# Norm and projection reordered with longer rings, the close block's residual in four pieces, and one table load in front of its last pass

## The chip, the cores and the metric

One NeuronCore of a Trainium2 chip runs the whole program in one launch. The metric is the device time in microseconds (us) of that core, the median over runs. The engines named here are PE (TensorE: matmuls, with PEld for its weight loads), ACT (ScalarE), DVE (VectorE), POOL (GpSimd) and SP (SyncE, which here only issues DMAs). Each runs its own list of instructions in order, and they wait for each other through semaphores.

## The reference

A vision tower on x of 4 images, 64 channels, 56x56 pixels (so 12544 tokens of 64 channels) runs these steps, each after the one before:

```
h = token mixer(x)                                   # 3x3 unfold, gated
h = LN(h + block(h))                                 # block: h + mamba(LN(h)), then h + MLP(LN(h)), exact gelu
h = LN(h + experts(h))                               # top-1 of 8 experts
h = LN(h + attention(h))                             # 8 heads of 8 channels, qkv = h @ W + b, masked softmax
h = LN(h + ffn(h))                                   # top-511 tokens of an image pass an MLP
```

LN is a layer norm over the 64 channels without gain and bias, (x - mean) / sqrt(var + 1e-5). Inside the block the norms have a gain and a bias. All is float32.

## The kernel before

The program is a row of stages, each a function with its own instruction lists for the five engines. After each stage all engines meet at a barrier (the line of `nc.all_engine_barrier()`, L2345), so a stage that ends earlier lets all that follow start earlier. Tokens are handled in `NU` = 14 units of 448 columns; the two halves of the tokens lie on partitions 0 to 63 and 64 to 127, so a unit is a tile of 128 x 448.

The change touches two stages. Within each engine's list the order is written out by hand; a `Done` counter's `wait(eng, n)` waits for item n, and `wait_free(eng, n, depth)` waits until item n - depth has been consumed, so depth is the length of a ring.

**`close_block`** ends the block. It holds three passes over the 14 units.

- First pass: PE multiplies the scan's output `yz` by `wo` (L1016); DVE adds the residual `h0` (L1121, `h1`); POOL adds `h0` once more for later use (L1153, `hs`); PE centres `h1` (L1023); ACT squares (L1085); PE averages the squares (L1029); ACT takes Ln (L1090) and Exp with scale -0.5 (L1093), which is 1/sqrt(var); DVE multiplies (L1127) and applies gain and bias (L1130, `m2`). `h0` comes by four DMAs that POOL issues (L1149): two halves of the tokens times two halves of the units. SP and ACT issue the weights' DMAs, and after them SP issues `yz`, one DMA for each unit. PE starts when all weights are there (`w_in`) and the first `yz`.
- Second pass: the MLP with Gelu on ACT (L1101).
- Third pass: the layer norm of the sum, with the same helper `normalize` on ACT (square L1085, Ln L1090, Exp L1093), the centring and averaging on PE (L1058, L1064), and the product on DVE (L1140).

ACT holds one table set at a time. The list of the first pass begins with `act.preload_act_table_set("natural_log_exp_and_others")` (L1071). Nothing stands in front of the third pass, and there the build places loads by itself.

**`norm_qkv`** is the layer norm before attention and the projections to q, k and v. Its lists run over a counter n, and each engine works in iteration n on units behind it:

- PE, iteration n: centre unit n (L1478; needs the product of unit n-2, since `ps_cen` has two banks), average the squares of n-1 (L1483), project unit n-3 to q and k (L1491), then to v (L1499, 12 or 16 small matmuls; needs the copies of v of unit n-4, since `ps_v` is a ring of one).
- ACT, iteration n: square n (L1516), Ln and Exp of n-1 (L1521, L1524), scale and bias of q, k of n-3 (L1530, `qk`), its bf16 part (L1535, `firsts`), and the second bf16 part of n-4 (L1539, `seconds`).
- DVE, iteration n: product of n-2 (L1553, `a2_done`), and of n-5 the remainder (L1562, `rests`), the largest magnitude (L1564, `peaks`) and the copies of v (L1571, L1575, `v_done`), then the third bf16 part of n-6 (L1581, `thirds`).
- SP and POOL store the three parts of q and of k (L1444), two DMAs each for a unit; SP also stores v in pieces (L1461), behind units 4, 6, 11 and 13.

`qk` and `rest` are rings of 2, `parts` is a ring of `RP` = 4.

Of the kernel before, what the change touches and what calls it, by code (L numbers as in the profile page):

```python
# [965 lines left out]
def close_block(nc, sems, A):  # L966

    with ExitStack() as ctx:
# [14 lines left out]
        yz_in, h0_in = [m.sem(f"yz_in{i}") for i in range(RY)], [m.sem(f"h0_in{i}") for i in range(2)]  # L983
# [84 lines left out]
        def _(act):  # L1068
# [40 lines left out]
        def _(dve):  # L1109
# [33 lines left out]
        @block.gpsimd  # L1143
        def _(pool):
            hs_done.start(pool)
            for p in range(2):
                for s in range(2):
                    cols = slice(s * HALF_T + p * (HALF_T // 2), s * HALF_T + (p + 1) * (HALF_T // 2))
                    pool.dma_start(h0[C * s:C * s + C, NU // 2 * p:NU // 2 * (p + 1), :].rearrange("c u t -> c (u t)"),  # L1149
                                   A["h0"][:, cols]).then_inc(h0_in[p], 16)  # L1150
# [246 lines left out]
def norm_qkv(nc, sems, A):  # L1397
# [10 lines left out]
    with ExitStack() as ctx:  # L1408
# [7 lines left out]
        qk, rest = m.sb("qk", [2 * C, 2, 2, CH]), m.sb("rest", [2 * C, 2, 2, CH])  # L1416
# [89 lines left out]
        def _(act):  # L1506
# [5 lines left out]
            for n in range(N + 5):  # L1512
# [12 lines left out]
                if 3 <= n < N + 3:  # L1525
                    u = n - 3
                    qk_mm.wait(act, u)
                    rests.wait_free(act, u, 2)
                    act.wait_ge(peaks, max(u - 1, 0))
                    act.activation(qk[:, u % 2, :, :], ps_qk[:, :, 0:CH], ACT.Identity, bias=b[:],  # L1530
                                   scale=sc[:]).then_inc(qks.sem, 1)
# [3 lines left out]
                    act.activation(parts[:, u % RP, :, 0, :], qk[:, u % 2, :, :], ACT.Copy).then_inc(firsts.sem, 1)  # L1535
                if 4 <= n < N + 4:
                    u = n - 4
                    rests.wait(act, u)
                    act.activation(parts[:, u % RP, :, 1, :], rest[:, u % 2, :, :], ACT.Copy).then_inc(seconds.sem, 1)  # L1539

        @block.vector
        def _(dve):
# [2 lines left out]
            dve.wait_ge(w_in, NW)  # L1545
            dve.tensor_tensor(b[:], b[:], sc[:], ALU.mult).then_inc(scaled, 1)
            for n in range(2, N + 6):
                if n < N + 2:
                    u = n - 2
                    i, j = divmod(u, NJ)  # L1550
# [4 lines left out]
                if 5 <= n:  # L1555
                    u = n - 5
                    if u < N:
                        i, j = divmod(u, NJ)
                        firsts.wait(dve, u)
                        seconds.wait_free(dve, u, 2)  # L1560
                        thirds.wait_free(dve, u, 2)
                        dve.tensor_tensor(rest[:, u % 2, :, :], qk[:, u % 2, :, :], parts[:, u % RP, :, 0, :],  # L1562
                                          ALU.subtract).then_inc(rests.sem, 1)
                        dve.tensor_reduce(now[:, u:u + 1], qk[:, u % 2, :, :].rearrange("p s t -> p (s t)"), AX_X, ALU.max,  # L1564
                                          apply_absolute_value=True).then_inc(peaks, 1)
                        v_mm.wait(dve, u)
                        if j == 0:
                            dve.wait_ge(v_filled, 6 * (i + 1))
                        full = [t for t in tiles_of[j] if t < NKT - 1]
                        for s in range(2):  # L1570
                            last = dve.tensor_copy(v[:, i, s, :, full[0]:full[-1] + 1, 0:HD],  # L1571
                                                   ps_v[:, s, 0:C * len(full)].rearrange("p (t h d) -> p h t d", h=HEADS, d=HD))
                        if len(full) < len(tiles_of[j]):
                            at = C * len(full)
                            last = dve.tensor_copy(v[0:last_rows, i, :, :, NKT - 1, 0:HD],  # L1575
                                                   ps_v[0:last_rows, :, at:at + C].rearrange("p s (h d) -> p s h d", h=HEADS))
                        last.then_inc(v_done.sem, 1)
                    if n >= 6:
                        u = n - 6
                        seconds.wait(dve, u)  # L1580
                        dve.tensor_tensor(parts[:, u % RP, :, 2, :], rest[:, u % 2, :, :], parts[:, u % RP, :, 1, :],  # L1581
                                          ALU.subtract).then_inc(thirds.sem, 1)
            dve.wait_ge(peaks, N)
            dve.tensor_reduce(peak[:], now[:], AX_X, ALU.max).then_inc(peaks, 1)
# [888 lines left out]
```

## Time and profile before

| what | before |
|---|---|
| median of 3 runs | 5134.16 us (5122.85 to 5144.6) |
| the profiled execution, own time | 5124.75 us |
| its span, first to last instruction | 5123.0 us |
| mean granted TensorE clock | 0.852 |
| PE, DVE, ACT, POOL busy | 80%, 76%, 60%, 48% |
| `close_block`, first issue to last product | 1879.94 to 2053.27 us |
| `norm_qkv`, first issue to attention's first instruction | 2348.20 to 2502.32 us |

The busy shares are means over stages with different limits; what a change in one stage is worth is read from that stage. Times in rows are microseconds from the first instruction of the span; a duration marked ns is in nanoseconds.
### The profile page before, as it was taken

The page shows a single profiled execution, that of the slowest core. Times are in us where ns is not written, and L with a number is a line of the kernel's source. Part 1 is how long each engine was busy: PE and PEld are TensorE (multiplying, and loading weights), DVE is VectorE, ACT ScalarE, POOL GpSimd, SP SyncE. Part 2 cuts the span into 40 slices and gives each one's busy share as a digit, 9 for nine tenths or more (in the row PEclk, how much of TensorE's full clock was granted, in tenths as well). Part 3 has the DMA queues.
Part 4 walks back from the last instruction along what each step waited for, and adds up shares of the span by engine and source line. Part 5 has one row for each costly group of instructions (what it writes and reads, how often), then busy time and mean ns, then how long its engine had stood idle before and what let it go on. Part 6 is the DMA issues. An engine that isn't in the chain of part 4 may idle for free. (4 is left out here: it accounts for less than half of the span.)

```text
span 5123.0 us, 85726 instructions
## 1 busy us (share of the span) xinstructions
PE 4087.0 (80%) x23932; PEld 1224.0 (24%) x23932; DVE 3869.4 (76%) x4442; ACT 3091.0 (60%) x6227; POOL 2455.4 (48%) x1993
## 2 busy tenths in 40 slices
PE   4957477777777767896389998999999999999877
PEld 1223111111111112343122222222222222222223
DVE  2448799999999962574488888888888888888525
ACT  2457455555555537223248777777777877778744
POOL 0022599999999960000024444444444444444411
PEclk9978666666666668897579999999999999999978
DMA  5346311111111030001501111111111111111011
GB/s 118 87 134 238 96 41 44 44 35 38 44 44 43 29 86 11 11 1 35 131 28 41 43 43 36 31 42 43 42 32 36 43 43 41 31 37 43 14 32 30
DMA packets 159599, 261.11 MB, mean 51 GB/s; under 512 B 56592, under 2 KB 126207, under 8 KB 158655
## 3 DMA queue, kind: packets, MB, share of 16 engines
q1 hardware_dynamic: 131834, 188.88, 13.5%
q0 software_dynamic: 24960, 66.32, 4.2%
q8 instruction: 216, 3.54, 0.3%
q14 instruction: 217, 1.77, 0.1%
q10 hardware_dynamic: 2372, 0.60, 0.1%
HBM read 173.37 MB, written 81.45 MB: 50 GB/s over the span
## 5 line engine op out<-in xcount | busy, mean ns | idle before, releaser
L1872 DVE TENSOR_REDUCE sb_att_pm<-att_ps_m 128x2 f32<-128x784 f32 (+10 forms) x1920 | 1874.7, 1027 | 387.6 <-PE att_ps_m L1831 329.8
L1854 ACT ACTIVATE sb_att_prob<-att_ps_s 128x448 f32<-128x448 f32 (+5 forms) x3744 | 1699.8, 535 | 595.0 <-PE att_ps_s L1802 513.8
L1802 PE MATMUL att_ps_s<-sb_att_qb,sb_att_kb 64*128 64x448 bf16 (+5 forms) x3744 | 926.8, 354 | 138.7 <-ACT sb_att_prob L1854 58.2
L1817 PE MATMUL att_ps_o<-sb_att_prob,sb_att_vh 128*32 128x448 f32 (+5 forms) x7488 | 1002.6, 541 | 0.0
L914 DVE TENSOR_TENSOR_SCAN sb_scan_h<-scan_ps_dt,sb_scan_last,sb_scan_drive 128x448 f32<-128x448 f32 x896 | 963.8, 1131 | 0.4 <-ACT scan_ps_dt L878 0.4
L946 POOL TENSOR_TENSOR sb_scan_ch<-sb_scan_h,sb_scan_mid 128x896 f32<-128x896 f32 x448 | 920.5, 2077 | 0.4
L878 ACT ACTIVATE scan_ps_dt<-scan_ps_dt,sb_scan_a_neg 128x448 f32<-128x448 f32 x896 | 506.7, 604 | 569.2 <-PE scan_ps_dt L852 566.9
L1897 POOL TENSOR_TENSOR sb_att_low<-sb_att_o,sb_att_one 64x448 f32<-64x448 f32 x224 | 208.1, 929 | 1153.3 <-ACT sb_att_o L1861 1153.2
L1831 PE MATMUL att_ps_m<-sb_att_kb,sb_att_qb 64*128 64x392 bf16 (+10 forms) x3840 | 620.9, 352 | 151.1 <-DVE sb_att_pm L1872 82.2
L852 PE MATMUL scan_ps_dt<-sb_scan_dtq,sb_scan_sel 96*128 96x448 bf16 x896 | 353.8, 491 | 223.5 <-DVE sb_scan_h L914 222.7
L1802 PEld LDWEIGHTS att_ps_s<-sb_att_qb,sb_att_kb 64*128 64x128 bf16 x3744 | 276.0, 93 | 987.8 <-ACT sb_att_prob L1854 875.6
L832 PE MATMUL scan_ps_du<-sb_scan_duq,sb_scan_sel 96*128 96x448 bf16 x896 | 355.3, 492 | 117.9 <-DVE sb_scan_drive L902 73.7
L939 POOL TENSOR_TENSOR sb_scan_drive<-sb_scan_dus,sb_scan_mid 128x896 f32<-128x896 f32 x168 | 349.0, 2077 | 53.9 <-ACT sb_scan_dus L872 37.0
L843 PE MATMUL scan_ps_y<-sb_scan_ch,sb_scan_ysel 128*32 128x448 f32 x1792 | 342.8, 853 | 27.6 <-POOL sb_scan_ch L946 26.3
L902 DVE TENSOR_TENSOR sb_scan_drive<-scan_ps_du,sb_scan_mid 128x896 f32<-128x896 f32 x280 | 305.7, 1092 | 34.5 <-PE scan_ps_du L832 20.1
L1831 PEld LDWEIGHTS att_ps_m<-sb_att_kb,sb_att_qb 64*128 64x128 bf16 x3840 | 196.9, 95 | 503.0 <-DVE sb_att_pm L1872 415.0
L1904 POOL TENSOR_TENSOR sb_att_o<-sb_att_o,sb_att_low 32x448 f32<-32x448 f32 x224 | 252.0, 1125 | 26.7 <-POOL sb_att_low L1901 17.9
L1899 POOL TENSOR_TENSOR sb_att_o<-sb_att_o,sb_att_low 64x448 f32<-64x448 f32 x224 | 252.8, 1129 | 17.6
L1817 PEld LDWEIGHTS att_ps_o<-sb_att_prob,sb_att_vh 128*32 128x32 f32 x7488 | 169.0, 109 | 226.4 <-issue 201.6
L1901 POOL TENSOR_TENSOR sb_att_low<-sb_att_o,sb_att_one 32x448 f32<-32x448 f32 x224 | 206.6, 922 | 17.6
L852 PEld LDWEIGHTS scan_ps_dt<-sb_scan_dtq,sb_scan_sel 96*128 96x128 bf16 x896 | 56.2, 105 | 654.4 <-DVE sb_scan_h L914 559.3
L1597 POOL MEMSET sb_qk_v<- 128x72 f32 x4 | 0.7, 242 | 410.2 <-POOLq L2345 410.2
(278 smaller groups left out, 4014.7 us busy)
## 6 DMA issues: line engine op xcount, KB each, us to landing
sb_att_qb<-mid_q_rows SPq DMA_DIRECT2D x768, 49.0 KB
sb_scan_mid<-mid_mamba SPq DMA_DIRECT2D x28, 896.0 KB
mid_mamba<-sb_inp_res POOLq DMA_DIRECT2D x28, 672.0 KB, 6.2
mid_dt_parts<-sb_inp_parts POOLq DMA_DIRECT2D x28, 672.0 KB, 6.8
sb_att_kb<-mid_k_rows SPq DMA_DIRECT2D x128, 147.0 KB
sb_att_kb<-mid_k_rows SPq DMA_DIRECT2D x128, 98.0 KB
sb_scan_dtq<-mid_dt_parts SPq DMA_DIRECT2D x84, 112.0 KB
sb_scan_duq<-mid_dt_parts SPq DMA_DIRECT2D x84, 112.0 KB
```

What stands on the lines that cost most here:

```text
L832: mult = pe.matmul(ps_du[:, e, 0:CH], sel[:, g % 8, :], duq[:, p, g // 8, :], start=True, stop=True)
L843: mult = pe.matmul(ps_y[p][32 * q:32 * q + 32, 0:CH], ysel[:, r, :], ch[:, i % NC, :], start=r == 0, stop=r == 7, tile_position=(0, 32 * q))
L852: pe.matmul(ps_dt[i % NDT][:, 0:CH], sel[:, g % 8, :], dtq[:, p, g // 8, :], start=True, stop=True).then_inc(dt_mm.sem, 1)
L878: act.activation(dst, dst, ACT.Exp, scale=a_neg[:, g:g + 1]).then_inc(decays.sem, 1)
L914: dve.tensor_tensor_scan(h[:, i % NH, :], ps_dt[i % NDT][:, 0:CH], drive[:, i % NDR, :], last[:, i:i + 1], ALU.mult, ALU.add).then_inc(sca ...
L939: pool.tensor_tensor(drive[:, s:s + 2, :], dus[:, kind[u] % 2, :, :], both(mid[:, b % 2, B_ROW, :]), ALU.mult).then_inc(pooled.sem, 1)
L946: pool.tensor_tensor(ch[:, c:c + 2, :], h[:, s:s + 2, :], both(mid[:, u // GP % 2, C_ROW, :]), ALU.mult).then_inc(weighted.sem, 1)
L1802: mult = pe.matmul(ps_s[s][:, live:CH], kb2[rows, p, k0:k0 + KT], qb2[rows, p, q0 + live:q0 + CH], start=True, stop=lo >= hi)
L1817: mult = pe.matmul(ps_o[32 * k:32 * k + 32, live:CH], vh[:, h, VW * kt:VW * kt + 32], prob[:, s, k, live:CH], start=kt < 4, stop=kt >= n_t ...
L1831: mult = pe.matmul(ps_m[s][:, e, 0:w], qb1[rows, h, q0:q0 + KT], kb1[rows, h, k0:k0 + w], start=True, stop=not masked)
L1854: act.activation(prob[:, s, kt % 4, live:CH], ps_s[slot(p, tile, NT, NS)[0]][:, live:CH], ACT.Exp).then_inc(exps.sem, 1)
L1872: dve.tensor_reduce(pm[:, h, t, 2 * k:2 * k + 2], ps_m[s][:, :, 0:w], AX_X, ALU.max).then_inc(max_read.sem, 1)
```

## The change

In `close_block` the residual comes in four pieces of 1, 3, 4 and 6 units (eight DMAs in place of four), DVE waits for the piece of a unit at the piece's first unit, POOL too, and one table load stands in front of the third pass. In `norm_qkv` the copies of v move to the head of DVE's iteration and one iteration earlier (unit n-4 where it was n-5); `seconds` moves one iteration later (n-5); the rings `qk` and `rest` grow from 2 to 3, `parts` from 4 to 5.

```diff
 close_block
+        pieces = [(0, 1), (1, 4), (4, 8), (8, NU)]
...
+            act.preload_act_table_set("natural_log_exp_and_others")
             var_mm.wait(act, NU - 1)
             nrms.wait(act, NU - 1)
             for u in range(NU + 1):
                 normalize(u, cen3_mm, ...)
...
-                    dve.wait_ge(h0_in[0], 32)
-                    if u >= NU // 2:
-                        dve.wait_ge(h0_in[1], 32)
+                    for i, (lo, _) in enumerate(pieces):
+                        if u == lo:
+                            dve.wait_ge(h0_in[i], 32)
...
-            for p in range(2):
+            for i, (lo, hi) in enumerate(pieces):
                 for s in range(2):
-                    pool.dma_start(h0[C * s:C * s + C, NU // 2 * p:NU // 2 * (p + 1), :] ...
+                    pool.dma_start(h0[C * s:C * s + C, lo:hi, :] ...
             for u in range(NU):
                 h1_done.wait(pool, u)
+                for i, (lo, _) in enumerate(pieces):
+                    if u == lo:
+                        pool.wait_ge(h0_in[i], 32)
 norm_qkv
-        RW, RP = 3, 4
+        RW, RP, RQ = 3, 5, 3
 ACT
-                    rests.wait_free(act, u, 2)
-                    act.wait_ge(peaks, max(u - 1, 0))
+                    rests.wait_free(act, u, RQ)
+                    act.wait_ge(peaks, max(u - RQ + 1, 0))
...
-                if 4 <= n < N + 4:
-                    u = n - 4
+                if n >= 5:
+                    u = n - 5
                     rests.wait(act, u)
                     act.activation(parts[:, u % RP, :, 1, :], ...
 DVE
             for n in range(2, N + 6):
+                if 4 <= n < N + 4:
+                    u = n - 4
+                    v_mm.wait(dve, u)
+                    (the copies of v, then v_done)
                 if n < N + 2:
                     (product of n - 2, as before)
                 if 5 <= n:
                     (remainder and largest magnitude of n - 5)
-                    v_mm.wait(dve, u)
-                    (the copies of v, then v_done)
                 if n >= 6:
                     (third part of n - 6, as before)
```

## Rows read from the trace of the kernel before

**Rows 1.** Busy time by stretch of `close_block`: before PE, then its three passes.

```profile
1876.00:1901.06 25.06, 0.00 (x0) 0.00 (x0) 0.00 (x0) 1.28 (x1) 2.07 (x4) 0.50 0.81 175
1901.06:1941.78 40.72, 37.99 (x113) 12.56 (x113) 23.12 (x42) 24.44 (x42) 15.86 (x14) 0.96 0.46 139
...
1991.40:2053.00 61.60, 30.57 (x58) 10.97 (x56) 9.15 (x15) 59.13 (x70) 0.00 (x0) 0.79 0.00 1
```

**Rows 2.** Groups of instructions in the third pass, 1991.4 to 2053.3.

```profile
L1090 ACT ACT_TABLE_LOAD x14 | 18.0, 1283 | 0.2
L1093 ACT ACT_TABLE_LOAD x14 | 18.0, 1283 | 0.3
```

**Rows 3.** Timeline of the third pass: its start, and one turn further on.

```profile
1992.59 1.16 ACT L1085 ACTIVATE sb_close_sq<-close_ps 128x448 f32<-128x448 f32 x2 [3.02 <-PE close_ps L1058]
...
2010.83 1.28 ACT L1090 ACT_TABLE_LOAD   x1
2011.18 0.99 PE L1058 MATMUL close_ps<-sb_keep,sb_close_center 128*128 128x448 f32 x2 [2.52 <-DVE sb_keep L1140]
2012.01 0.92 PE L1064 MATMUL close_ps<-sb_close_sq,sb_close_mean 128*128 128x448 f32 x2
2012.13 0.63 ACT L1090 ACTIVATE sb_close_ln<-close_ps,sb_close_eps 128x448 f32<-128x448 f32 x1
2012.78 1.28 ACT L1093 ACT_TABLE_LOAD   x1
2014.07 0.58 ACT L1093 ACTIVATE sb_close_rstd<-sb_close_ln 128x448 f32<-128x448 f32 x1
```

**Rows 4.** Groups on ACT over the span: the load that the last stage's list asks for.

```profile
L2249 ACT ACT_TABLE_LOAD x1 | 1.3, 1283 | 0.0
```

**Rows 5.** DMA queues in 1892:1894 (packets, MB, share), q0 POOL's, q10 ACT's.

```profile
q0 software_dynamic: 42, 0.40, 94.9%
...
q10 hardware_dynamic: 42, 0.00, 1.6%
```

**Rows 6.** The same in 1898:1901.

```profile
q10 hardware_dynamic: 279, 0.10, 17.8%
q0 software_dynamic: 1, 0.00, 0.1%
```

**Rows 7.** The waits in 1876:1945, the one in front of PE's first matmul.

```profile
PEld close_ps L1016 <- DMA sb_close_b<-in_mlp_b: 30.0, 1, 30.0
```

**Rows 8.** Timeline of `norm_qkv`: iteration 9, with the product and the copy inside it.

```profile
2417.30 1.86 PE L1478 MATMUL qk_ps_cen<-sb_keep,sb_qk_center 128*128 128x448 f32 x2
2418.95 1.70 PE L1483 MATMUL qk_ps_var<-sb_qk_sq,sb_qk_mean 128*128 128x448 f32 x2
...
2420.58 1.87 PE L1491 MATMUL qk_ps_qk<-sb_keep,sb_qk_w 64*128 64x448 f32 x4
...
2421.96 0.62 DVE L1553 TENSOR_TENSOR sb_keep<-qk_ps_cen,sb_qk_rstd 128x448 f32<-128x448 f32 x1 [5.37 <-ACT sb_qk_rstd L1524]
...
2424.50 0.74 DVE L1571 COPY sb_qk_v<-qk_ps_v 128x256 f32<-128x256 f32 x2
...
2425.30 1.25 PE L1499 MATMUL qk_ps_v<-sb_qk_wv,sb_keep 64*128 64x64 f32 x16 [2.85 <-DVE sb_qk_v L1571]
```

**Rows 9.** Busy time by stretch: the scan, then `norm_qkv`'s steady part and its tail.

```profile
1700.00:1760.00 60.00, 46.81 (x166) 8.91 (x168) 59.16 (x58) 32.29 (x70) 58.49 (x31) 0.61 0.21 61
...
2371.82:2455.22 83.40, 54.26 (x203) 26.51 (x201) 37.04 (x54) 42.46 (x56) 9.08 (x15) 0.70 0.35 80
2455.22:2485.20 29.98, 18.79 (x84) 9.52 (x82) 20.59 (x30) 15.46 (x18) 6.73 (x12) 0.56 0.46 126
```

**Rows 10.** One group of DVE in `norm_qkv`'s steady part, 2371.82:2455.22.

```profile
L1581 DVE TENSOR_TENSOR sb_qk_parts<-sb_qk_rest,sb_qk_parts 128x896 bf16<-128x896 f32 x8 | 8.6, 1081 | 0.0
```

**Rows 11.** DMA queues after the last third part, 2486:2500.

```profile
q1 hardware_dynamic: 4071, 1.97, 84.3%
```

**Rows 12.** Timeline after that: attention's first instruction.

```profile
2502.32 0.10 POOL L1967 MEMSET sb_att_one<- 128x1 f32 x1 [15.33 <-POOLq L2345]
```

More of the change, by code:

```diff
@@ L982, in close_block @@
         w_in = m.sem("w_in")
-        yz_in, h0_in = [m.sem(f"yz_in{i}") for i in range(RY)], [m.sem(f"h0_in{i}") for i in range(2)]
+        yz_in, h0_in = [m.sem(f"yz_in{i}") for i in range(RY)], [m.sem(f"h0_in{i}") for i in range(len(pieces))]
         names = ("out_mm", "h1_done", "hs_done", "cen_mm", "squares", "var_mm", "lns", "rstds", "nrms", "m2_done",
@@ L1145, in _ @@
             hs_done.start(pool)
-            for p in range(2):
+            for i, (lo, hi) in enumerate(pieces):
                 for s in range(2):
-                    cols = slice(s * HALF_T + p * (HALF_T // 2), s * HALF_T + (p + 1) * (HALF_T // 2))
-                    pool.dma_start(h0[C * s:C * s + C, NU // 2 * p:NU // 2 * (p + 1), :].rearrange("c u t -> c (u t)"),
-                                   A["h0"][:, cols]).then_inc(h0_in[p], 16)
+                    pool.dma_start(h0[C * s:C * s + C, lo:hi, :].rearrange("c u t -> c (u t)"),
+                                   A["h0"][:, s * HALF_T + lo * CH:s * HALF_T + hi * CH]).then_inc(h0_in[i], 16)
             for u in range(NU):
                 h1_done.wait(pool, u)
+                for i, (lo, _) in enumerate(pieces):
+                    if u == lo:
+                        pool.wait_ge(h0_in[i], 32)
                 pool.tensor_tensor(hs[:, u, :], h1[:, u % RH, :], h0[:, u, :], ALU.add).then_inc(hs_done.sem, 1)
@@ L1412, in norm_qkv @@
         wv, ident_f = m.sb("wv", [128, C]), m.sb("ident", [128, 128])
-        RW, RP = 3, 4
+        RW, RP, RQ = 3, 5, 3
         keep = A["keep"]
         sq, ln, rstd = (m.sb(n, [128, RW, CH]) for n in ("sq", "ln", "rstd"))
-        qk, rest = m.sb("qk", [2 * C, 2, 2, CH]), m.sb("rest", [2 * C, 2, 2, CH])
+        qk, rest = m.sb("qk", [2 * C, RQ, 2, CH]), m.sb("rest", [2 * C, RQ, 2, CH])
         parts = m.sb("parts", [2 * C, RP, 2, 3, CH], BF16)
@@ L1527, in _ @@
                     qk_mm.wait(act, u)
-                    rests.wait_free(act, u, 2)
-                    act.wait_ge(peaks, max(u - 1, 0))
-                    act.activation(qk[:, u % 2, :, :], ps_qk[:, :, 0:CH], ACT.Identity, bias=b[:],
+                    rests.wait_free(act, u, RQ)
+                    act.wait_ge(peaks, max(u - RQ + 1, 0))
+                    act.activation(qk[:, u % RQ, :, :], ps_qk[:, :, 0:CH], ACT.Identity, bias=b[:],
                                    scale=sc[:]).then_inc(qks.sem, 1)
@@ L1534, in _ @@
                         act.wait_ge(o[u % RP], 32 * (u // RP))
-                    act.activation(parts[:, u % RP, :, 0, :], qk[:, u % 2, :, :], ACT.Copy).then_inc(firsts.sem, 1)
-                if 4 <= n < N + 4:
-                    u = n - 4
+                    act.activation(parts[:, u % RP, :, 0, :], qk[:, u % RQ, :, :], ACT.Copy).then_inc(firsts.sem, 1)
+                if n >= 5:
+                    u = n - 5
                     rests.wait(act, u)
-                    act.activation(parts[:, u % RP, :, 1, :], rest[:, u % 2, :, :], ACT.Copy).then_inc(seconds.sem, 1)
+                    act.activation(parts[:, u % RP, :, 1, :], rest[:, u % RQ, :, :], ACT.Copy).then_inc(seconds.sem, 1)
         @block.vector
@@ L1547, in _ @@
             for n in range(2, N + 6):
+                if 4 <= n < N + 4:
+                    u = n - 4
+                    i, j = divmod(u, NJ)
+                    v_mm.wait(dve, u)
+                    if j == 0:
+                        dve.wait_ge(v_filled, 6 * (i + 1))
+                    full = [t for t in tiles_of[j] if t < NKT - 1]
+                    for s in range(2):
+                        last = dve.tensor_copy(v[:, i, s, :, full[0]:full[-1] + 1, 0:HD],
+                                               ps_v[:, s, 0:C * len(full)].rearrange("p (t h d) -> p h t d", h=HEADS, d=HD))
+                    if len(full) < len(tiles_of[j]):
+                        at = C * len(full)
+                        last = dve.tensor_copy(v[0:last_rows, i, :, :, NKT - 1, 0:HD],
+                                               ps_v[0:last_rows, :, at:at + C].rearrange("p s (h d) -> p s h d", h=HEADS))
+                    last.then_inc(v_done.sem, 1)
                 if n < N + 2:
@@ L1559, in _ @@
                         firsts.wait(dve, u)
-                        seconds.wait_free(dve, u, 2)
-                        thirds.wait_free(dve, u, 2)
-                        dve.tensor_tensor(rest[:, u % 2, :, :], qk[:, u % 2, :, :], parts[:, u % RP, :, 0, :],
+                        seconds.wait_free(dve, u, RQ)
+                        thirds.wait_free(dve, u, RQ)
+                        dve.tensor_tensor(rest[:, u % RQ, :, :], qk[:, u % RQ, :, :], parts[:, u % RP, :, 0, :],
                                           ALU.subtract).then_inc(rests.sem, 1)
-                        dve.tensor_reduce(now[:, u:u + 1], qk[:, u % 2, :, :].rearrange("p s t -> p (s t)"), AX_X, ALU.max,
+                        dve.tensor_reduce(now[:, u:u + 1], qk[:, u % RQ, :, :].rearrange("p s t -> p (s t)"), AX_X, ALU.max,
                                           apply_absolute_value=True).then_inc(peaks, 1)
-                        v_mm.wait(dve, u)
[L1567 to L1577, printed above, removed]
                     if n >= 6:
@@ L1580, in _ @@
                         seconds.wait(dve, u)
-                        dve.tensor_tensor(parts[:, u % RP, :, 2, :], rest[:, u % 2, :, :], parts[:, u % RP, :, 1, :],
+                        dve.tensor_tensor(parts[:, u % RP, :, 2, :], rest[:, u % RQ, :, :], parts[:, u % RP, :, 1, :],
                                           ALU.subtract).then_inc(thirds.sem, 1)
```

## The prediction

> **What bounds the kernel now.** The page first: over the whole span no engine is full, but its shares are means over stages that end at barriers, so I read the two stages that the change touches. Busy time by stretch comes next [rows 1]. In the close block's first pass PE is busy 37.99 of 40.72 us: PE sets its pace. In the third pass ACT is busy 59.13 of 61.60 us and PE only 30.57: ACT sets it. The groups of that pass say with what: 28 table loads of 1283 ns, 36.0 us together, half of them in front of Ln, half in front of Exp [rows 2]. The timeline shows the chain: load, Ln, load, Exp, with nothing between them [rows 3].
>
> In `norm_qkv` no engine is full: over the 83.40 us from iteration 4's centring to iteration 13's PE is busy 54.26, ACT 42.46, DVE 37.04 [rows 9]. So a loop of waits bounds it, nine turns of 9.27 us. The timeline gives the loop [rows 8]: PE centres and averages; the product on DVE waits for ACT's Exp (5.37 us idle in front of it); the remainder, the magnitude and then the copy of v come behind it on DVE; PE stands 2.85 us until that copy ends, and only then does its v block, and behind that the next centring. The granted clock is 0.70 there, so PE changes between its two levels: the centring takes 1.86 us [rows 8], the same tile in the close block 0.99 [rows 3].
>
> **The change part by part.**
>
> *Table load.* It is asked for behind the last Gelu. ACT is idle for 3.02 us in front of the third pass's first square [rows 3], and the load's 1.28 us lie there; without that cover it costs 1.28. That the automatic loads go away I read from the last stage: the same three functions, the same named set asked for once behind its Gelu, and one load [rows 4]. So 27 loads leave ACT's chain and one moves into idle time: 27 x 1.283 = 34.6 us, the upper end. What is late next is PE and DVE. ACT's own work in a turn is 0.54 + 0.63 + 0.58 and some 0.08 of gaps, 1.8 us; PE's is twice 0.83, 1.7 (centring to average is 2011.18 to 2012.01, [rows 3]); from a centring through square, average, Ln, Exp and product to the same bank free again, three units on, is 3.8 us for two turns, 1.9 each. I take 1.9: 14 x 1.9 plus a start and an end of 2 us is 28.6 us against 61.6 [rows 1], a saving of 33 us. At the lower clock PE would need 3.3 us a turn and the saving would be 15; but PE would then be busy nearly all the time, as in the first pass, where the granted clock is 0.96 [rows 1], so I count 30 as the lower end.
>
> The Trainium skill (ScalarE: Activation LUTs, section "What ACT_TABLE_LOAD costs") gives a switch of sets 1283 ns for the load and about 1380 ns more for a drain. The trace agrees with the load and shows no drain: Exp starts 1.29 us after its load does [rows 3]. With the drain, 27 loads would be an estimated 72 us, more than the whole pass takes, so the row is used.
>
> *Residual in pieces.* PE starts at 1901.06, when the last of ACT's small weight DMAs has landed (30.0 us of waiting, [rows 7]). While POOL's big transfers run, its queue and ACT's take turns, 42 packets each in 2 us, and the big packets use 94.9% of the time [rows 5]; ACT's last 279 packets pass only when POOL's are through [rows 6]. Four pieces make the same bytes into twice as many packets, so up to 256 more of ACT's packets pass before that, nearly the 279. Ends: 0 (bytes alone count) and 2.9 us (the stretch from 1898 to PE's start, 3 us). I take 2, nearer to the packet count. POOL issues eight DMAs in place of four (2.07 us for four [rows 1]); it has nothing else to do until PE and DVE have made the first `h1`, after 1901. The new waits on POOL and DVE are for pieces that have landed before PE starts; queued behind them are the additions L1153 and L1121, which so wait for nothing new. Should a late piece come after its unit, it would hold DVE and then PE; the last is needed eight units, some 20 us, on.
>
> *Order in `norm_qkv`.* PE's v block of unit n-3 no longer waits for a copy that comes behind the product: the copy is at the head of DVE's iteration. The wait is exchanged for another: the product of n-2 stands behind the copy of n-4, which waits for all of PE's iteration n-1, and PE's next centring waits for the product. So a turn becomes all of PE's work and then copy and product in series.
>
> At the upper clock: centring, average and projection 0.83 to 0.85 each [rows 3], v 1.25 for 16 small matmuls and some 0.95 for 12 [rows 8], together 3.6; handoff 0.1, copy 0.7 and product 0.62 [rows 8], handoff 0.1: 5.1 us. At the lower clock PE's parts take 1.65 + 1.63 + 1.65 (starts in [rows 8]) and v some 1.75 (my estimate from 1.25), 6.7, and the turn 8.1. ACT's work is 42.46 / 9 = 4.7 us a turn and DVE's 4.1 [rows 9]; both fit into 5.1, ACT barely: `seconds` one iteration later keeps it from waiting for DVE at the end of a turn. The moved copies issue no DMA; SP's and POOL's stores still wait for `thirds`, and v's for the store of the same unit.
>
> The clock decides between 5.1 and 8.1. The nearest rows: PE busy 93% at 0.96 and 50% at 0.79 in the close block [rows 1], 65% at 0.70 here with stands of about 3 us, and 78% at only 0.61 in the scan [rows 9]. The new turn has PE busy 72% with a stand of 1.5 us. I take three quarters of the turns at the upper level: 5.9 us.
>
> Then: before, 83.40 + 29.98 = 113.4 us from iteration 4's centring to the last third part [rows 9]. After: iteration 4 starts 1.6 later, since its product now stands behind the first copy; nine turns, 53.1; one more turn and PE's last full block, 5.9 + 3.5; then DVE alone, with 4 remainders, 4 magnitudes and 5 third parts (13 x 1.08 [rows 10]), a product and the copies of three units, less overlaps, 16.5. Sum 80.6, a saving of 32.8 us. Ends: all turns at 8.1 give a saving of about 10, all at 5.1 about 41.
>
> *Stores.* The third parts come closer together, the stores' bytes stay. After the last third part the DMAs still run until attention starts at 2502.32, 17 us, with SP's queue taking 84.3% of all 16 engines [rows 11, 12]. The stage's share of 0.35 and 0.46 [rows 9] becomes about 0.6 over the shorter stretch, still under 1, but the pieces of v bunch. I take 3 us longer at the end. Ends: 0 and 10.
>
> *Rings.* A longer `qk` and `rest` let ACT run a turn ahead of DVE, which in the present loop waits for PE anyway; `parts` of 5 gives a store two turns, 10 us or more, to land, in place of one that has shrunk. I count both at nothing; without them the new turn would wait for stores.
>
> **Sum.** 33 + 2 + (32.8 - 3) = 65 us. The profiled execution took 5124.75 us, at the fast end of the three runs (median 5134.16, 5122.85 to 5144.6). From it the sum gives 5060; from the median 5069. Between them, nearer to the median, from 5132: 5067 us.
>
> **The rivals** (all from 5132).
> 1. *The clock stays low in `norm_qkv`.* For it: 0.61 in the scan at 78% busy. Against it: no stand as long as now. Turns of 7.3 to 8.1, saving 10 to 18 there, 42 to 50 in all: 5086. The Trainium skill (TensorE: Matmul & The Clock Gate, section "HAM oscillation — how this bites in real kernels") says that stands between bursts let the clock fall again and again; the trace agrees for the present order, at 0.70.
> 2. *The clock stays high throughout.* Turns of 5.1, 41 us there, 73 in all: 5059.
> 3. *The stores become the bound.* The bunched pieces of v stretch the end by 10 us instead of 3 and hold ACT's `firsts` for 5 more inside: 53 in all, 5079.
> 4. *The load doesn't do what it says*: the automatic ones stay. Then 32 us are left, less 1.28 if the cover is missing too: 5101. The one load of the last stage speaks against it [rows 4].
> 5. *Slower.* The copy at the head of DVE's list locks the engines into one row: PE's iteration at the lower clock 6.7, copy and product 1.4, then DVE's other three (3.1) and ACT's three big ones (3.0) before PE goes on: 14.2 a turn. Ten turns longer by 4.9 are 49, and with the close block's 35 taken off the kernel is 14 us slower, 5146. It decides from 12.8 us a turn. Against it: PE's centring waits for the product alone, which comes before those six.
>
> **How the numbers follow.** Forecast 0.50, rivals 1 to 5: 0.20, 0.15, 0.09, 0.03, 0.03. The forecast's own ends (third pass 30 to 34.6, pieces 0 to 2.9, turns of 5.5 to 6.5, stores 0 to 6) give 5055 to 5081; with rivals 1 to 3 and half of the runs' spread of 22 us the range is 5044 to 5096. What a measurement here can tell from no change is about 0.5%, 26 us. All but rival 5 save more than that, rival 4 with little room: faster 0.94, same 0.04, slower 0.02.
>
> **What would show each step.** Third pass: one table load behind the last Gelu, none at L1090 and L1093 in it, Exp every 1.9 us, the pass some 29 us. PE's first matmul of the close block 1 to 3 us sooner after the stage begins. `norm_qkv`: PE idle in front of L1478, released by the product, and not in front of L1499; centring to centring 5.1 or 8.1 by the clock. Wrong if: loads remain, the turn is above 8.1, PE idles for stores, or the gap from last third part to attention is over 27 us.

## The result, and the profile after

| | before | after |
|---|---|---|
| median | 5130.59 us (5122.85 to 5144.60, 4 runs) | 5044.79 us (5044.27 to 5047.12, 4 runs) |
| profiled execution, its span | 5124.75, 5123.0 | 5044.68, 5043.0 |
| mean granted clock | 0.852 | 0.857 |

The ratio is 0.984 (95% interval 0.9824 to 0.9857): 86 us less by the medians, 80.0 by the profiled spans. The prediction said 5067, range 5044 to 5096; the result lies at the very foot of that range.

Line numbers move a little after the change: L1478 is L1482, L1553 is L1572, L1571 is L1560, L1499 is L1503, L1090 is L1091, L1093 is L1094, and the barrier is L2352. Busy time by stretch, after: `close_block` before PE, its first pass, its third pass, then `norm_qkv`'s nine steady turns and its tail (length, PE, PEld, DVE, ACT, POOL busy, clock, DMA share, GB/s).

```profile
1876.00:1896.06 20.06, 0.01 (x2) 0.04 (x2) 0.00 (x0) 1.28 (x1) 4.11 (x8) 0.50 0.97 223
1896.06:1936.40 40.34, 38.01 (x112) 12.51 (x112) 22.78 (x41) 24.46 (x42) 15.85 (x14) 0.96 0.45 138
1986.38:2015.22 28.84, 23.48 (x58) 9.48 (x56) 9.42 (x15) 23.13 (x42) 0.00 (x0) 1.00 0.00 1
2335.17:2378.38 43.21, 31.19 (x200) 17.39 (x201) 34.09 (x52) 38.63 (x53) 8.85 (x14) 1.00 0.48 121
2378.38:2401.69 23.31, 12.57 (x82) 7.95 (x82) 22.64 (x31) 17.13 (x21) 6.98 (x12) 0.69 0.91 212
```

Against [rows 1]: the third pass is 28.8 us where it was 61.6 to 61.9; ACT's work in it fell from 59.13 to 23.13, the first pass is unchanged. Against [rows 9]: nine turns take 43.2 us in place of 83.4, the tail 23.3 in place of 30.0. PE has the same matmuls in the nine turns (200 and 203 on record), but is busy with them for 31 us rather than 54: the granted clock is 1.00, not 0.70.

The chain on ACT at the border of the third pass (timeline):

```profile
1983.56 1.00 ACT L1102 ACTIVATE sb_close_hid<-close_ps,sb_close_b 128x896 f32<-128x896 f32 x1
1984.57 1.28 ACT L1104 ACT_TABLE_LOAD   x1
1987.57 1.16 ACT L1086 ACTIVATE sb_close_sq<-close_ps 128x448 f32<-128x448 f32 x2 [1.72 <-PE close_ps L1059]
...
1993.06 0.63 ACT L1091 ACTIVATE sb_close_ln<-close_ps,sb_close_eps 128x448 f32<-128x448 f32 x1 [0.21 <-PE close_ps L1065]
1993.72 0.58 ACT L1094 ACTIVATE sb_close_rstd<-sb_close_ln 128x448 f32<-128x448 f32 x1
```

One load is left of the 28, in ACT's idle time behind the last Gelu (the square would have waited for PE anyway), and Ln is followed by Exp with nothing between them; compare [rows 3].

One turn of `norm_qkv` (timeline, PE and DVE; [rows 8] is the same place before):

```profile
2349.66 1.02 PE L1482 MATMUL qk_ps_cen<-sb_keep,sb_qk_center 128*128 128x448 f32 x2 [1.39 <-DVE sb_keep L1572]
2350.52 0.92 PE L1487 MATMUL qk_ps_var<-sb_qk_sq,sb_qk_mean 128*128 128x448 f32 x2
2351.36 1.02 PE L1495 MATMUL qk_ps_qk<-sb_keep,sb_qk_w 64*128 64x448 f32 x4
2352.22 0.78 PE L1503 MATMUL qk_ps_v<-sb_qk_wv,sb_keep 64*128 64x64 f32 x12
...
2353.05 0.62 DVE L1560 COPY sb_qk_v<-qk_ps_v 128x192 f32<-128x192 f32 x2 [0.45 <-PE qk_ps_v L1503]
2353.58 0.61 DVE L1572 TENSOR_TENSOR sb_keep<-qk_ps_cen,sb_qk_rstd 128x448 f32<-128x448 f32 x1
...
2354.25 0.64 PE L1482 MATMUL qk_ps_cen<-sb_keep,sb_qk_center 128*128 128x448 f32 x1 [1.25 <-DVE sb_keep L1572]
```

The loop is the row that the prediction drew: PE's four parts, copy, product, next centring, 4.59 us here and 4.95 with 16 small matmuls, 4.80 in the mean. PE stands once in a turn, 1.25 to 1.45 us in the nine, and for the product.

Where the 80.0 us of the spans came from, by the starts and ends of the stages: stages ahead of `close_block`, which nothing touched, 4.4; from its first issue to PE's first matmul 0.6; its first two passes 0; third pass 33.0; experts -1.2; `norm_qkv`'s first issue to its last third part 46.7 (137.0 to 90.3); from there to attention's first instruction -1.2 (17.1 to 18.3); attention to the end -2.3. The terms with nothing changed in them, 4.4, -1.2 and -2.3, show how far two executions of equal code differ.

**A number to keep in mind for all runs.** The last stage's norm, from ACT's first square to the end of the span, takes 46 us in 10 of the 14 profiled executions and 48.6, 55.6, 55.6 and 70.2 in the other four, with the same instructions (the last section says what differs). So where less than 10 us matters I compare the stretch that both ends of this noise leave out: from `close_block`'s first issue to that first square. It is 3197.1 us before and 3121.5 after.

### The profile page after: what moved, and what is told of

Same layout as the page of the kernel before. It is cut to its first block and busy times, and to the rows that moved or that the text cites. A ratio compares the mean times of both kernels' runs of the same rounds, so it can differ in the third digit from the quotient of the medians.

```text
span 5043.0 us, 85697 instructions
## 1 busy us (share of the span) xinstructions
PE 4051.0 (80%) x23932; PEld 1210.6 (24%) x23932; DVE 3868.3 (77%) x4442; ACT 3055.3 (61%) x6200; POOL 2456.8 (49%) x1997
## 5 line engine op out<-in xcount | busy, mean ns | idle before, releaser
L902 DVE TENSOR_TENSOR sb_scan_drive<-scan_ps_du,sb_scan_mid 128x896 f32<-128x896 f32 x280 | 305.7, 1092 | 31.7 <-PE scan_ps_du L832 17.8
L1911 POOL TENSOR_TENSOR sb_att_o<-sb_att_o,sb_att_low 32x448 f32<-32x448 f32 x224 | 251.7, 1124 | 26.8 <-POOL sb_att_low L1908 18.0
L1913 POOL DMA_DIRECT2D mid_att<-sb_att_o x224 | 122.4, 546 | 139.9 <-POOL sb_att_o L1911 136.2
```

## Experiments

### One table load alone

```diff
 close_block of before
+            act.preload_act_table_set("natural_log_exp_and_others")
             var_mm.wait(act, NU - 1)
```

> The kernel before with the one table load alone. Theory: the third pass of the close block shrinks from 61.6 to 28.6 us and nothing else changes: 33 us less, about 5097. Rival (the loads were partly cover for PE and DVE, and part of the gain in the changed kernel came from elsewhere): 15 to 25 us less.

Median 5097.16 us, ratio 0.9925 (0.9900 to 0.9950), 37.5 us less than the kernel before in the same series. The stretch is 3166.9 us, 30.2 less than before. The third pass alone says it most sharply: 61.87 us in the two profiled executions without the load, 28.82 to 28.84 in the twelve with it. The other 2.8 us of the 30.2 are scatter of stages that nothing touched. The load is worth nearly what the 27 others took from ACT's chain (33.0 of 34.6 us), as the prediction had it, and the rival (15 to 25 us) is out.

### The new `norm_qkv` alone

```diff
 kernel before, with norm_qkv of after
-        RW, RP = 3, 4
+        RW, RP, RQ = 3, 5, 3
...
```

> The kernel before with the changed norm and projection alone. Theory (the stages' gains add, since barriers stand between them): turns of 4.8 us at the upper clock level, the stage 45 us shorter, about 5085. Rival (the clock in this stage depends on what went before it in the changed kernel): turns of 5.9 to 8.1, 10 to 33 us less.

Median 5083.99 us, ratio 0.9912 (0.9889 to 0.9935); the stretch 3157.4, 39.7 less. 30.2 and 39.7 are 69.9 of the 75.6 us of both; of the missing 5.7, 3.3 lie in this run's own steady part and the rest is within the scatter of stages with equal code. Its nine turns took 46.5 us in place of 43.2, because two of them ran partly at the lower level (clock 0.74), behind a stand no longer than the others':

```profile
2394.49 1.70 PE L1478 MATMUL qk_ps_cen<-sb_keep,sb_qk_center 128*128 128x448 f32 x2 [1.39 <-DVE sb_keep L1568]
...
2401.18 1.56 PE L1478 MATMUL qk_ps_cen<-sb_keep,sb_qk_center 128*128 128x448 f32 x2 [1.45 <-DVE sb_keep L1568]
```

### The old order with PE kept busy

How much of the gain is the clock, how much the order? The kernel after, but with the old `norm_qkv` and four matmuls of the centring's size, whose result nobody reads, in PE's wait for the copy.

```diff
 norm_qkv of before, PE
+                    for _ in range(4):
+                        pe.matmul(ps_peak[:, 0:CH], center[:], keep[:, unit_of(u)], start=True, stop=True)
                     v_done.wait_free(pe, u, 1)
```

> The changed kernel with the old order and the old rings of the norm and projection, and four extra centring-sized matmuls on PE in front of its wait for the copy of v; their result is used by nothing. Theory A (the clock is worth a good part of the gain): the clock stays at 1.00, the turn falls from 9.3 to 7.5 us, the stage loses some 18 of its 137 us, about 5078 in all. Theory B (the order alone makes the gain, PE's speed is hidden): the turn stays near 9.3 or grows with the extra work, about 5096 or more.

Median 5086.27 us (5081.67 to 5088.02). The busy time of nine turns:

```profile
2341.36:2407.14 65.78, 61.83 (x274) 29.55 (x272) 36.91 (x54) 40.80 (x54) 8.87 (x14) 1.00 0.43 101
```

The clock is 1.00 and the turn 7.31 us, though PE does 3.3 us more. The fillers end 0.5 us before the copy lets PE go on, so they hide. The median lies between the two that were expected; since this run's attention took some 10 us more than that of the kernel after, with the same code, I go by the turn. Of the 4.47 us by which the turn shrank (9.27 to 4.80), 1.96 are the clock alone, in the old order, and 2.51 the order at a constant clock.

### The copy's place alone

```diff
 norm_qkv of after
-        RW, RP, RQ = 3, 5, 3
+        RW, RP, RQ = 3, 4, 2
 ACT
-                if n >= 5:
-                    u = n - 5
+                if 4 <= n < N + 4:
+                    u = n - 4
```

> The kernel after, with the old rings (parts of 4, qk and rest of 2) and the second parts in their old place; of the change in norm_qkv only the copy's place at the head of DVE's iteration is left. Theory A: the copy's place is nearly the whole of it; a turn of 4.8 to 5.0 us at clock 1.00, median 5045 to 5050. Theory B: ACT now waits for the remainder in each turn, since the remainder ends 1 us after the second part starts in the kernel after; a turn of about 5.6 us, ten turns longer by 0.8, median about 5053, and ACT's wait for L1581's counterpart shows in every turn. Theory C (the prediction's word on the rings): stores hold the first parts; ACT or DVE wait for a DMA, turns above 6 us, median above 5057.

Median 5050.34 us, ratio 0.9847 (0.9827 to 0.9866). Nine turns took 43.21 us, the same as after. The tail took 26.8 us in place of 23.3. On ACT, in the tail (timeline):

```profile
2385.84 0.95 ACT L1539 ACTIVATE sb_qk_parts<-sb_qk_qk 128x896 bf16<-128x896 f32 x1 [3.14 <-DMA mid_q_rows<-sb_qk_parts]
```

and behind it on PE:

```profile
2388.72 1.83 PE L1487 MATMUL qk_ps_var<-sb_qk_sq,sb_qk_mean 128*128 128x448 f32 x2 [2.35 <-ACT sb_qk_ln L1525]
```

With `parts` of 4 the first part waits for a store, three times in the tail and 5.3 us in all; ACT is late, PE stands 2.35 us, and the average behind that stand runs at the lower level. So theory A holds for the turn, and theory C's wait for stores is there too, but only in the tail and not in the turns.

### The longer rings without the copy's new place

```diff
 norm_qkv of after, DVE
-                if 4 <= n < N + 4:         (copies of v, unit n-4, at the head)
...
                     (remainder and largest magnitude of n - 5)
+                    (copies of v, unit n-5)
```

> The kernel after, with the copy of v back behind the magnitude; the longer rings and the later second parts stay. Theory A (copy's place is the cause): the loop of before is back, a turn of 9.3 us at a clock near 0.70, 45 us longer than after, median about 5090. Theory B (the rings or the later second part carry part of the gain): a turn of 6 to 8 us, median 5060 to 5080.

Median 5096.41 us, ratio 0.9938 (0.9917 to 0.9959), stretch 3171.3. The turn is 9.39 us at clock 0.69: the loop of before, whole. The rings and the later second part give nothing to the turn.

### The second parts back, the rings long

```diff
 norm_qkv of after, ACT
-                if n >= 5:
-                    u = n - 5
+                if 4 <= n < N + 4:
+                    u = n - 4
```

> The kernel after with the longer rings, and only the second parts back in their old place, one iteration sooner. In the run with both undone the turn was the same 4.77 us, but the stretch from iteration 13's centring to the last third part took 26.8 us in place of 23.3 to 23.4 in the six runs that have both. Theory A (the second parts' place: ACT waits at the end of each turn for the remainder, so PE's last average waits for Ln, and the clock falls): 26.8 us again, ACT's idle time of about 0.5 us in front of the second part in every other turn. Theory B (the rings): 23.3 to 23.4 us. The turn is 4.77 us either way.

One execution, 5048.02 us. The tail took 24.1 us. (The runs that have both parts of the change, with 23.3 to 23.4 us, are five, not six as the expectation says.) So of the 3.5 us that the tail was longer with both undone, about 0.8 belong to the second parts and the rest to the rings. ACT waits 8.2 us in ten waits for the remainder here, 3.6 in two after, and PE's loop hides nearly all of it. One of the nine turns ran at the lower level in part and took 1.65 us more than in the kernel after (6.24 for 4.59).

### PE's stand made longer

```diff
 norm_qkv of after, DVE
                     v_mm.wait(dve, u)
+                    dve.memset(pause[:], 0.0)        # 128 x 896, read by nobody
```

> The kernel after, with one write of zeros into a tile of 128x896 on DVE ahead of the copy of v in each turn, which lengthens PE's stand from 1.4 us by the length of that write (not in any trace here; at most the 1.08 us of a remainder). Nothing of the result changes. Theory A: the turn is a plain series and the clock stays at 1.00; the turn grows by just the write's length, to 5.3 to 5.9 us. Theory B: the clock answers to the length of PE's stands; a stand of 2 to 2.5 us takes it down to 0.7 to 0.8, PE's four parts get longer too, and the turn is 6.5 to 8 us.

One execution, 5079.49 us. The write holds up the copy by 0.73 us on DVE (it starts at 2358.70, the copy at 2359.43), yet the turn is 7.57 us, not 5.5. Busy time of the nine turns:

```profile
2338.65:2406.82 68.17, 48.29 (x201) 23.91 (x201) 39.96 (x61) 40.48 (x53) 8.85 (x14) 0.72 0.38 95
```

and its timeline on PE at the head of a turn:

```profile
2353.23 1.84 PE L1483 MATMUL qk_ps_cen<-sb_keep,sb_qk_center 128*128 128x448 f32 x2 [2.13 <-DVE sb_keep L1575]
2354.86 1.70 PE L1488 MATMUL qk_ps_var<-sb_qk_sq,sb_qk_mean 128*128 128x448 f32 x2
```

The stand is 2.13 to 2.32 us in place of 1.25 to 1.45, the clock 0.72 in place of 1.00, and in the turn shown two of PE's four parts run at the lower level. Theory B holds in kind.

### The longer stand, filled

The run above, with two matmuls behind PE's v block that nobody reads.

```diff
 PE
                     mm.then_inc(v_mm.sem, 1)
+                    for _ in range(2):
+                        pe.matmul(ps_peak[:, 0:CH], center[:], keep[:, unit_of(u)], start=True, stop=True)
```

> The run with one write of zeros on DVE ahead of the copy (turn 7.57 us at clock 0.72), and now two matmuls of the centring's size, whose result nobody reads, behind PE's v block: at the upper level they take 1.6 to 1.7 us of a stand of 2.1 to 2.2. Theory B (PE's stand sets the clock): the clock is back at 1.00 and the turn is 4.77 plus the 0.67 to 0.81 of the write, 5.4 to 5.6 us. Rival (the longer turn comes from DVE's or ACT's side, and the clock follows it): the turn stays at 7 us or more, or grows by the two matmuls.

One execution, 5059.11 us, 20 less than without the extra work on PE (21.3 less by the stretch, 3131.8 for 3153.1). Busy time of the nine turns:

```profile
2339.92:2390.98 51.06, 46.50 (x236) 23.49 (x237) 39.97 (x61) 39.53 (x53) 8.84 (x14) 1.00 0.45 112
```

and PE's stand in one of them (timeline):

```profile
2345.74 1.02 PE L1483 MATMUL qk_ps_cen<-sb_keep,sb_qk_center 128*128 128x448 f32 x2 [0.56 <-DVE sb_keep L1577]
```

The turn is 5.67 us at clock 1.00. It is the clearest of the runs: the same DVE and ACT work, more PE work, a shorter turn. The sum of the turn before and the write, 4.80 and 0.73, would be 5.53; the last 0.14 us stand at the write's two ends (DVE, the same turn):

```profile
2349.35 0.81 DVE L1560 MEMSET sb_qk_pause<- 128x896 f32 x1 [1.67 <-PE qk_ps_v L1504]
2350.07 0.55 DVE L1565 COPY sb_qk_v<-qk_ps_v 128x192 f32<-128x192 f32 x2
```

PE's v block begins at 2348.30, so the write starts 1.05 us behind that, where in the kernel after the copy starts 0.83 us behind it (2352.22 to 2353.05); the copy itself is 0.06 us shorter.

### Two writes

```diff
+                    dve.memset(pause[:], 0.0)
+                    dve.memset(pause2[:], 0.0)
```

> The kernel after with two writes of zeros (0.75 us each, on two tiles) ahead of the copy. If the clock stayed as with one write (0.72), the turn would be 7.57 plus 0.75: 8.3 us. If it falls on with the stand, to 0.60 or less, up to 9.5 us. Were the clock 1.00, as a plain series wants, 6.3 us.

One execution, 5098.69 us. The turn is 8.76 us at clock 0.69, with stands of 3.07 to 3.26 us, 0.4 us above the 8.3 that an unchanged clock would give. No turn runs wholly at the lower level: turns of some 7.8 and 9.4 us alternate, with two and with three of PE's four parts there. With stands of more than 2 us the clock stays near 0.7 whether they are 2.1, 2.85 or 3.2 us.

### The residual behind the weights

Why did four pieces bring 0.6 us and not 2? Here POOL sends only the first piece at once, the other three when all weights are there.

```diff
 close_block of after, POOL
             for i, (lo, hi) in enumerate(pieces):
+                if i == 1:
+                    pool.wait_ge(w_in, NW)
```

> The changed kernel with POOL's pieces of the residual behind the first held back until all weights have landed. Theory (the big transfers in front of the small weights set PE's start, pieces or not): PE starts 8 to 12 us sooner, and the first pass stays at 2.6 us a unit: 5034 to 5038. Rival (the bytes of the residual are needed early anyway, PE then waits for them or for yz): the start moves, the pass grows by as much, 5042 to 5046.

Median 5049.96 us (5043.26 to 5070.90), ratio 0.9833 (0.9813 to 0.9854); the stretch 3123.5, 2.0 more than after: no gain, as the rival had it. PE did start early, 8.45 us after the first issue in place of 20.55. But then it stood, for the residual and for `yz`:

```profile
1883.97 3.11 PE L1017 MATMUL close_ps<-sb_close_yz,sb_close_wo 128*64 128x448 f32 x8 [15.79 <-DMA sb_close_b<-in_mlp_b]
...
1893.31 1.16 DVE L1123 TENSOR_TENSOR sb_close_h<-close_ps,sb_close_h 128x448 f32<-128x448 f32 x2 [6.74 <-DMA sb_close_h<-mid_h]
1893.99 1.86 PE L1024 MATMUL close_ps<-sb_close_h,sb_close_center 128*128 128x448 f32 x2 [5.06 <-DVE sb_close_h L1123]
...
1904.05 1.76 PE L1017 MATMUL close_ps<-sb_close_yz,sb_close_wo 128*64 128x448 f32 x4 [4.22 <-DMA sb_close_yz<-mid_yz]
```

Its last multiplication by `wo` starts at 53.9 us from the first issue, after at 53.7. The twelve microseconds gained at the start were all given back: the DMA engines are full meanwhile, so what the next unit needs is delayed by bytes that nobody needs yet. Busy time in the two stretches that hold these stands (the last three numbers are clock, DMA share, GB/s):

```profile
1890.00:1896.00 6.00, 2.01 (x3) 1.18 (x4) 1.16 (x2) 0.11 (x1) 1.99 (x2) 0.80 1.03 240
...
1902.00:1908.00 6.00, 3.95 (x8) 1.32 (x8) 0.94 (x2) 0.48 (x1) 1.13 (x1) 0.72 0.95 252
```

### The residual unit by unit

```diff
 close_block of after, POOL (h0_in is a ring of four semaphores)
+            fetch(0)
+            pool.wait_ge(w_in, NW)
+            for u in range(1, 4):
+                fetch(u)
             for u in range(NU):
                 h1_done.wait(pool, u)
+                if u + 4 < NU:
+                    fetch(u + 4)
                 pool.tensor_tensor(hs[:, u, :], ...)
```

> The kernel after, with h0 brought unit by unit: unit 0 first, units 1 to 3 behind the weights, unit u+4 once unit u has been used. Theory A (order of the bytes): PE starts 12 us sooner, as in the run with the pieces behind the weights, but doesn't stand for units 1 and for yz afterwards; the first pass ends 7 to 10 us sooner than in the kernel after, at 42 to 46 us after the stage's first issue in place of 53.7; median 5035 to 5040. Theory B (bytes alone): the two inputs of a unit, some 670 KB at 282 GB/s, take 2.4 us, as long as PE's turn of 2.6; PE stands for yz or h0 now and then, and the pass ends within 3 us of the kernel after; median 5042 to 5047.

PE starts at 8.6 us and its last multiplication by `wo` at 46.9, in place of 53.7: the first pass ends 6.7 us sooner, just under the 7 that theory A named. In the next run, which has the same `close_block`, the last one starts at 48.3, 5.4 us sooner. So the order of the bytes is worth 5 to 7 us here. The stretch is 3113.7 us, 7.8 less than after. The median is 5045.40 us (5038.55 to 5049.51), ratio 0.9831 (0.9813 to 0.9849), not to be told from that of after: the profiled execution lost 9.6 us in its last stage again. This is the fastest stretch here, 83.4 us less than before.

### The same, and one filler in `norm_qkv`

```diff
 the run above, with, in norm_qkv, PE
                     mm.then_inc(v_mm.sem, 1)
+                    for _ in range(1):
+                        pe.matmul(ps_peak[:, 0:CH], center[:], keep[:, unit_of(u)], start=True, stop=True)
```

> As the run with h0 unit by unit, and in norm_qkv one matmul of the centring's size, whose result nobody reads, behind each v block, in PE's stand of 1.4 us (0.85 us of it). Theory A: the turn stays at 4.77 us, since the filler lies in the stand, and the clock, which falls to 0.68 in the kernel after behind iteration 13's centring, stays up longer: the stretch from that centring to the last third part, 23.1 us there and 26.8 in the run with the old rings, is at most 23.1. Theory B: the filler comes in front of the next centring and lengthens the turn by up to 0.3 us, and nothing is gained: ten turns, 3 us lost against the run with h0 alone.

Median 5045.15 us (5037.75 to 5052.03), ratio 0.9837 (0.9816 to 0.9858); stretch 3115.0. The turn is 4.80 us, so the filler costs nothing, and the tail 23.3 us, so it gives nothing, though the tail's clock is 0.83 where it was 0.69 in the kernel after. DVE is busy 22.7 of the 23.3 us: it sets the tail, and PE's clock hardly matters there. The tail is 23.3 us in all five runs with this `norm_qkv` and no write added, at clocks from 0.68 to 0.83.

## Why the prediction was right, and where its sizes were off

**Table load: right.** 33 us forecast, 33.0 in the third pass, 30.2 in the stretch of the run with the load alone. One load, an Exp every 1.9 us in the mean, and the clock at 1.00, as the prediction counted on. The price of 1283 ns a load without a drain is borne out: the drain of about 1380 ns more that the Trainium skill (ScalarE: Activation LUTs, section "What ACT_TABLE_LOAD costs") gives would have made 27 loads worth some 72 us, by its figures an estimate, and the pass shrank by less than half of that.

**Residual in pieces: 2 us forecast, 0.6 measured, not clear of the scatter.** PE starts 20.5 to 21.3 us after the stage's first issue in the eight runs with the four pieces sent at once (mean 20.8), 21.0 to 21.3 in the three without (mean 21.1). The step that failed is "I take 2, nearer to the packet count". The count itself came true. The small packets do pass one for one with POOL's, and SP's queue (q1) takes its turn as a third. DMA queues after, 1888:1892:

```profile
q0 software_dynamic: 96, 0.86, 100.7%
q10 hardware_dynamic: 95, 0.02, 4.1%
q1 hardware_dynamic: 95, 0.00, 2.4%
```

SP's queue did so before too, in the window of [rows 5]; those rows don't show it:

```profile
q1 hardware_dynamic: 43, 0.00, 2.3%
```

And few of ACT's packets are left behind POOL's big ones, which end at 1893.98: 33 of 896 in 1894:1897, in place of the 279 of [rows 6].

```profile
q10 hardware_dynamic: 33, 0.00, 1.1%
```

What was wrong is the step from there to 2 us: that what is let through earlier is time gained. The packets pass on the same engines, so POOL's transfers end later: 18.4 to 19.7 us after the first issue in the eight runs, 17.8 to 18.1 in the three. ACT's last packet is through at 19.3 to 20.4 us with the pieces and at 19.5 to 19.7 without, and PE starts behind that in both. The bound "bytes alone count", 0, is the one that held. Even a start 12 us sooner was worth nothing, until the bytes came in the order in which they are needed.

**Order in `norm_qkv`: the mechanism right, the clock mis-sized.** The forecast was 32.8 us; it was 46.7. The step was "I take three quarters of the turns at the upper level: 5.9 us". All nine turns ran at the upper level, which is rival 2 (chance 0.15). Its turn of 5.1 was also too long, mostly by the v block: it takes 0.78 and 1.00 us for 12 and 16 small matmuls, not 0.95 and 1.25; the row of 1.25 in [rows 8] lies across a change of level (the same 16 take 1.72 us one turn sooner). Turns: 9 x 4.80 = 43.2 in place of 53.1, so 9.9 of the missing 13.9, of which 7.2 are the clock (5.9 to 5.1) and 2.7 the rest (5.1 to 4.80); the tail 23.3 in place of 25.9, 2.6; the start -0.2 in place of -1.6, 1.4. The guess weighed busy shares (72%, as it was) and stands against one another. The runs with the writes show that in this loop the clock turns on what PE does in its stand: with 1.25 to 1.45 us nearly all turns are at the upper level (all nine in four of the six runs with this order and nothing added to the turn; in the other two, two turns and one ran lower in part), with 2.1 to 2.3 us the clock is 0.72, and with most of those 2.1 us filled it is 1.00 again. That the length of a stand alone decides is not shown. A longer stand and fillers also change how much of the turn PE works, and no run here parts the two. In the scan, at clock 0.61 [rows 9], PE's longest wait is 1.5 us, about as short as in the new order, though its matmuls are of other kinds (waits of PE in 1700:1760: total, times, longest):

```profile
PE scan_ps_dt L852 <- DVE sb_scan_h L914: 9.2, 10, 1.5
```

So short stands did not promise the upper level; that it came is in part luck.

The Trainium skill (TensorE: Matmul & The Clock Gate, section "HAM oscillation — how this bites in real kernels") names stands between bursts as what takes the clock down again and again. The filled and unfilled stands agree with it in kind: 0.72 without the fillers, 1.00 with them.

**Rings: counted at nothing, with the remark that the new turn would wait for stores without them.** Half right. The turn doesn't wait (4.80 us with the old rings too); the tail does, three times and 5.3 us in all, and is 3.5 us longer with the old rings and the old place of the second parts. Some 2.7 us of that, which the prediction counted at nothing, belong to the rings.

**Stores: 3 us forecast, 1.2 measured.** The DMA share is 0.48 in the nine turns and 0.91 in the tail, where about 0.6 was named for the stretch, and 1.2 us more came behind the last third part. In all runs that gap is 17.1 to 19.2 us. Rival 3 did not occur.

**Rivals 1, 4 and 5** did not occur; the longest of the nine turns with the new order and nothing added was 6.7 us, far from rival 5's 12.8.

**The sum.** 33 + 2 + 29.8 = 65 forecast; 33.0 + 0.6 + 46.7 - 1.2 = 79.1 measured by the same steps; 0.9 more came from stages with equal code. The rest of the 86 us between the medians is that the profiled execution of before was at the fast end of its runs. The forecast's own ends, 5055 to 5081, miss the result by 10 us. The range holds it, by less than 1 us, only through the half spread of 11 us below 5055. And 5055 is itself a slip: the terms listed at their best (34.6 for the third pass, 2.9 for the pieces, 36.8 for `norm_qkv` with turns of 5.5, 0 lost to the stores: 74.3 from 5132) give 5058, and 11 us below that is 5047, which the result would have missed. So the mechanisms were right, and that the number stayed inside the range is luck.

## What to carry to other kernels

Where a pass alternates two activation functions and no table load stands in front of it, count the loads in the groups before anything else: 27 of the 28 loads, 1.28 us each, were the safest gain here. When PE stands once in each turn of a loop, price the loop twice, at either clock: shortening the stand from 2.85 to 1.4 us gave 2.5 us a turn by the order and another 2.0 by the clock, and dummy matmuls in the stand show the second share alone. And when an early start is bought by holding big transfers back, check that the units behind it don't stand for the same bytes later.

## What the runs showed of the hardware that I had not expected

PE at the lower level for tens of microseconds while it never stands. In the last stage PE waits 5.05 us for a DMA, and then has work without a gap. In the kernel after, the clock is back at 1.00 some 10 us after PE resumes; in the run with the residual behind the weights it stays at 0.50 for 60 us with PE busy all the time:

```profile
4999.00:5035.00 36.00, 36.00 (x43) 12.13 (x44) 11.94 (x20) 12.08 (x21) 6.35 (x12) 0.50 0.18 39
```

The same 36 us in the kernel after:

```profile
4997.00:5033.00 36.00, 35.46 (x76) 12.90 (x76) 21.45 (x36) 21.98 (x38) 11.55 (x22) 0.93 0.32 71
```

The four long last stages are these: the clock came back 15 us after PE resumed in the one of 48.6 us, 30 us in the two of 55.6, 60 in the one of 70.2, and some 10 in the ten of 46. That costs 24 us in one execution, more than a third of what the whole change was expected to give, and is the largest scatter between equal stretches that the profiles show. The Trainium skill (TensorE: Matmul & The Clock Gate, section "What's actually happening") calls the clock's rise variable from run to run and its cost less than 1% of a typical span; the trace agrees on the size (24 of 5069 us, 0.5%). Why PE waits 10 us for the upper level in one execution and 60 in another, no run here shows. It stays open.

The other surprise: two executions with the same `norm_qkv` and the same stands of 1.25 to 1.45 us, one with no turn at the lower level and one with two that ran there in part. So the clock in the new order is held, but not by a wide margin.
